# A two-layer stack: a recurrence re-ordered, its mixing sums moved to TensorE, its routing spread, and layer 1's indirect DMAs paced

## The chip, the cores and the metric

The kernel runs on one core of a Trainium2 chip. Its engines are TensorE (PE: matmuls; PEld: the loads of their stationary operands), VectorE (DVE), ScalarE (ACT), GpSimd (POOL, which also issues all indirect DMAs here) and SyncE (SP, which issues most other DMAs). The metric is the device time of one launch in microseconds, the median of several runs.

## The reference

Two layers. Each normalises x, runs an attention part, adds it to x through a gate, normalises again, sends each token through a mixture of experts, and adds that to x. The data are 2 batches of 1024 tokens of 128 features. Cut to what matters here, layer 0 is a recurrence with a decay that depends on the data, followed by a choice of one expert of 16:

```python
dxa = x_last - x                               # x_last: the token before
xm  = x + dxa * miu_x
miu = lambda_ + einsum(tanh(xm @ A_lora), B_lora)   # 5 mixes
w_in, k_in, v_in, r_in, g_in = x[None] + dxa[None] * miu
k, v, r = k_in @ Wk.T, v_in @ Wv.T, r_in @ Wr.T
g = silu(g_in @ Wg.T)
w = td_miu + tanh(w_in @ td_A) @ td_B
# per head and token:  y = r @ (S + u k v^T);  S = exp(-exp(w)) S + k v^T
yn  = normalise(y) * gamma + beta
x   = x + gate * ((yn * g) @ Wo.T)
h   = layernorm(x) * (1 + cb) + sb
x   = x + gate2 * expert[argmax(h @ router)](h)     # one of 16
```

Layer 1 is a linear attention over 16 heads of 32 features with three states (S_K, C_QV, G) that are multiplied by 0.99 per token, and a mixture in which each token takes two of four experts.

## The kernel before, in words

Everything is written by hand: one instruction list per engine, in program order, with semaphores between the engines. Nothing is scheduled by a planner, so the order of the work on an engine is the order of the code.

**Layer 0, the recurrence** (`rwkv_phase`). The 1024 tokens are cut into 8 chunks of 128, both batches together, and `steps` runs a `step(i)` on every engine for each chunk i, with a drain behind the last. In a step a product tree of 7 levels (m = 0 to 6) builds the decayed operands: DVE makes `tot` and half of `rl` (L673, L674), POOL half of `kl` (L837), ACT copies the other halves (L984, L986), and PE forms the scores between leaves of the tree (L1117, L1228, L1234). In the same step three neighbours are served. Chunk i+1 is prepared: PE transposes it (L1048), ACT scales it into `hT`, POOL takes the difference `dxa` (L751), PE makes the low-rank mixes (L1063, L1066), DVE scales them by `dxa` (`mix`, L507), POOL adds `hT` to each of the five (its own `mix`, L756), and PE projects the sums (`project`, L1071 to L1087). Chunk i-1 is finished: `statistics` and `normalise` of y on DVE (L541 to L550), the deviation `grs` on POOL by a power (L792), `transpose_heads`, `scale_heads`, `gated_heads` (POOL `zT`, L797), PE's `output` (L1135), and POOL's `add` to x. And the layer norm of chunk i-1 ahead of the experts (`moe_input`, L564 to L578, with POOL's `nrstd`) and the router's logits of chunk i-2 (L1141, L1148) follow.

At the end of a step DVE copies the leaves' scores (L706) into `att` (L711), does `moe_input`, and updates the state from `kv` (L725); PE does the products with `att` and the state (L1255, L1258) and `kv` (L1270). `keep_busy` (L1130) is matmuls on constants whose result is used by nobody.

**Routing.** DVE picks each token's expert (`chosen`, `one_hot`), PE counts ranks, `place_of` and `next_of` turn them into slots, and POOL sends each tile of tokens to its slots with one indirect DMA (`send`, L825; 16 of them). Layer 0's expert phase starts when the last has landed.

**Layer 1** (`layer1_phase`). 8 chunks of 8 units (4 heads x 2 batches). PE runs a unit's matmuls as `project` (L1723 to L1725), `token_major` (L1738 to L1748), `products` (L1761, L1767), `from_states` (L1786, L1792) and `from_chunk` (L1810 to L1835), most of them on tiles of 32 rows or columns. The end of `from_chunk` raises the semaphore `s_right`. DVE masks the products (`h_masked`, L2160). POOL, per chunk: two indirect gathers of layer 0's expert results (`gather_results`, L1298) and, for the routing of layer 1, four indirect sends (`send`, L2383). PE counts layer 1's ranks with four small matmuls (`rank`, L1801, L1803) inside `from_chunk`.

## Time and profile before

| | us |
|---|---|
| median of 3 runs (lowest to highest) | 721.62 (721.46 to 731.47) |
| the profiled execution | 727.13 |
| its span | 725.4 |
| PE busy in it | 661.4 |
| DVE, ACT, POOL busy in it | 421.7, 302.0, 260.1 |
| front part and recurrence with its drain | 0 to about 203 |
| layer 0's experts | about 203 to 256 |
| layer 1's attention | 256 to 557 |
| layer 1's experts | 557 to 725 |

The busy shares say that PE is the engine with the most to do, but they are means over four stages with different limits; the stages have to be read apart. In the timeline rows of a later section, a row is one group of neighbouring instructions of a line: its start, the time that it covers, engine, line, operation, output and input, how many, and in brackets the idle time of the engine just ahead of it and what ended that. A matmul on 32-bit numbers shows as two records. Columns named PEclk give the clock that was granted to TensorE, as a share of full speed.

### The profile page before, as it was taken

How to read it: one execution, taken by the hardware profiler on the slowest of the kernel's cores; microseconds unless marked ns; L12 is line 12 of the kernel's file. 1: busy time of each engine (PE TensorE's matmuls, PEld its weight loads, DVE VectorE, ACT ScalarE, POOL GpSimd, SP SyncE). 2: the span in 40 equal slices, each digit the busy share in tenths (PEclk: the TensorE clock that was granted, in tenths of full speed). 3: DMA queues.
4: the chain of work that ended last, by engine and by line, in shares of the span. 5: the costliest groups of instructions: out<-in, count | busy, mean ns of one | idle time of the engine just before them, and what ended most of it. 6: DMA issues, size and time to landing. Idle time of an engine off the chain costs nothing.

```text
span 725.4 us, 26346 instructions
## 1 busy us (share of the span) xinstructions
PE 661.4 (91%) x10918; PEld 557.0 (77%) x10918; DVE 421.7 (58%) x1384; ACT 302.0 (42%) x1017; POOL 260.1 (36%) x403
## 2 busy tenths in 40 slices
PE   5798999897679969999999999999999899999996
PEld 4476766665579958888878787878876699998995
DVE  3667777677534236586748484767764654444443
ACT  1446665532035224454535343444442353333321
POOL 2356566456600120132434342434242242222225
PEclk9679999987879989999999998999999899999998
DMA  7999000000076200000000000000130455767461
GB/s 186 318 328 242 3 3 2 3 9 19 26 204 194 62 8 4 12 4 18 8 21 7 18 11 17 12 18 11 38 122 22 143 202 197 249 200 245 146 233 58
DMA packets 50487, 65.68 MB, mean 91 GB/s; under 512 B 5169, under 2 KB 40209, under 8 KB 47425
## 3 DMA queue, kind: packets, MB, share of 16 engines
q1 hardware_dynamic: 44992, 57.22, 25.3%
q0 software_dynamic: 2912, 6.03, 2.5%
q8 instruction: 87, 1.43, 0.8%
q10 hardware_dynamic: 2464, 0.76, 0.5%
q14 instruction: 32, 0.25, 0.1%
HBM read 49.45 MB, written 18.87 MB: 94 GB/s over the span
## 4 chain that ended last, share of the span: by engine, by line
PE 58%; DVE 2%; issue 1%; DMA 1%; another core or an unknown queue 1%; ACT 0%; POOL 0%; SPq 0%; DVEq 0%; POOLq 0%
PE bank L1903 6%; PE quad L1761 6%; PE quad L1885 5%; PE quad L1887 5%; PE bank L1786 5%; PE pair L1723 3%; PE bank L1810 3%; PE bank L1823 2%; PE quad L1767 2%; PE pair L1725 2%; PE pair L1724 2%; PE bank L1826 2%; PE bank L1813 2%; PE pair L1748 2%; PE bank L1792 2%
## 5 line engine op out<-in xcount | busy, mean ns | idle before, releaser
L2160 DVE TENSOR_TENSOR h_masked<-quad,const 128x1536 f32<-128x1536 f32 (+2 forms) x66 | 112.5, 1704 | 69.0 <-PE quad L1767 47.3
L1997 ACT ACTIVATE f_sa<-quad 128x256 f32<-128x256 f32 (+1 forms) x115 | 40.1, 351 | 94.3 <-PE quad L1887 76.3
L2274 DVE TENSOR_TENSOR f_hid<-f_sa,quad 128x256 f32<-128x256 f32 (+1 forms) x115 | 43.0, 379 | 53.4 <-ACT f_sa L1997 52.1
L1885 PE MATMUL quad<-f_xT,wall 128*128 128x256 f32 (+1 forms) x190 | 51.1, 351 | 3.6 <-DVE f_hid L2274 3.6
L1903 PE MATMUL bank<-wall,f_hid 128*128 128x128 f32 x390 | 50.7, 277 | 1.1 <-DVE f_hid L2277 0.9
L1903 PEld LDWEIGHTS bank<-wall,f_hid 128*128 128x128 f32 x390 | 47.8, 192 | 3.6 <-DVE f_hid L2277 2.8
L2383 POOL DMA_INDIRECT moe_slots<-g_pay,g_slot x28 | 28.3, 1010 | 61.2 <-DVE g_pay L2128 42.5
L1887 PE MATMUL quad<-f_xT,wall 128*128 128x256 f32 (+1 forms) x190 | 50.1, 346 | 0.0
L1974 ACT ACTIVATE h_gT<-bank 128x128 f32<-128x128 f32 x64 | 17.7, 277 | 74.3 <-PE bank L1813 74.3
L1761 PE MATMUL quad<-h_qk 32*128 32x128 f32 x1024 | 47.7, 301 | 0.2 <-DVE h_masked L2160 0.2
L1786 PE MATMUL bank<-h_qk,h_state 32*32 32x128 f32 x1024 | 46.4, 274 | 1.3 <-issue 1.3
L1761 PEld LDWEIGHTS quad<-h_qk 32*128 32x128 f32 x1024 | 35.3, 190 | 10.7 <-issue 8.4
L1130 PE MATMUL bank<-const 128*128 128x256 f32 x134 | 37.7, 421 | 2.9 <-DVE sbw L479 2.9
L2349 POOL TENSOR_TENSOR h_added<-h_added,mod_row 128x128 f32<-128x128 f32 x16 | 7.2, 452 | 92.1 <-ACT h_added L1970 92.1
L2454 POOL DMA_INDIRECT moe_out<-f_y,f_token x31 | 30.2, 975 | 28.0 <-DVE f_y L2286 19.9
L1948 ACT ACTIVATE h_qk<-pair 128x256 f32<-128x256 f32 x64 | 24.5, 383 | 37.7 <-PE pair L1725 37.7
L837 POOL TENSOR_TENSOR kl<-kl,tot 128x128 f32<-128x128 f32 x56 | 25.0, 446 | 35.1 <-DVE state L725 12.5
L1885 PEld LDWEIGHTS quad<-f_xT,wall 128*128 128x128 f32 x190 | 32.1, 194 | 6.8 <-DVE f_hid L2274 3.8
L1887 PEld LDWEIGHTS quad<-f_xT,wall 128*128 128x128 f32 x190 | 34.0, 194 | 3.3
L1978 ACT ACTIVATE h_oT<-bank 128x128 f32<-128x128 f32 x64 | 17.7, 277 | 45.1 <-PE bank L1835 36.1
L1298 POOL DMA_INDIRECT e_yt<-moe_slots,slot_of_token x16 | 16.2, 1013 | 52.9 <-DMA moe_slots<-e_yg 49.4
L1786 PEld LDWEIGHTS bank<-h_qk,h_state 32*32 32x32 f32 x1024 | 25.7, 104 | 11.4 <-issue 3.2
(412 smaller groups left out, 1850.1 us busy)
## 6 DMA issues: line engine op xcount, KB each, us to landing
wall<-moe_w SPq DMA_DIRECT2D x23, 1088.0 KB, 5.1
moe_slots<-blank SPq DMA_DIRECT2D x2, 2112.0 KB, 24.4
wall<-in_experts_dram SPq DMA_DIRECT2D x1, 4120.0 KB, 22.1
e_w<-in_experts_dram SPq DMA_DIRECT2D x15, 257.5 KB, 2.9
moe_slots<-blank SPq DMA_DIRECT2D x1, 1984.0 KB, 10.2
moe_slots<-e_yg SPq DMA_DIRECT2D x7, 256.0 KB, 3.6
f_xg<-moe_slots SPq DMA_DIRECT2D x12, 132.0 KB, 4.4
moe_w<-in_moe_w_dram SPq DMA_DIRECT2D x1, 1408.0 KB, 8.0
```

Source lines behind the costliest of these rows:

```text
L837: pool.tensor_tensor(halves(kl[m + 1], m)[:, :, 0], halves(kl[m], m)[:, :, 0], per(tot[m], m)[:, :, 1:2].to_broadcast([P, N >> (m + 1), 1 ...
L1130: pe.matmul(bank[of][:, 0:N], cst("ident"), const[:, 0:N], start=True, stop=True)
L1761: last = pe.matmul(quad[:, h, a * P:(a + 1) * P], qk[q][head(h), 1 - a, :], qk[q][head(h), a, :], start=True, stop=True, tile_position=(h ...
L1786: pe.matmul(left[head(h), part * P:(part + 1) * P], states[k][head(h), (0 if part else 2 * D):(D if part else 3 * D)], qk[k][head(h), 1 - ...
L1885: pe.matmul(up_bank(n, f)[:, 0:s], w[:, F1 + TAIL1 + f * P:F1 + TAIL1 + (f + 1) * P], x_of(n)[:, 0:s], start=True, stop=True)
L1887: pe.matmul(up_bank(n, f)[:, T1:T1 + s], w[:, f * P:(f + 1) * P], x_of(n)[:, 0:s], start=True, stop=True).then_inc(f_up, 1)
L1903: pe.matmul(acc[k], hid[n % 2][:, f, cols], w[:, 2 * F1 + f * C:2 * F1 + (f + 1) * C], start=(f == 0), stop=False)
L1997: act.activation(sa[g % 3][:, 0:s], up_bank(n, f)[:, 0:s], ACT.Silu).then_inc(f_sa, 1)
L2160: dve.tensor_tensor(masked[k % 4][:, :, a * P:z * P], quad[:, :, a * P:z * P], cst("causal")[:, None, a * P:z * P].to_broadcast([P, HPG, ( ...
L2274: dve.tensor_tensor(hid[n % 2][:, f, 0:s], sa[g % 3][:, 0:s], up_bank(n, f)[:, T1:T1 + s], ALU.mult)\
L2383: pool.indirect_dma_start(out=t["moe1_slots"], out_offset=bass.IndirectOffsetOnAxis(ap=slot[:, b * 2 + k:b * 2 + k + 1], axis=0), in_=pay[ ...
L2454: pool.indirect_dma_start(out=t["moe1_out"], out_offset=bass.IndirectOffsetOnAxis(ap=token_of[n % 2][:, k:k + 1], axis=0), in_=yg[n % 2][: ...
```

## The change

Line numbers from here on are those of the file before unless the row is from the changed one. The change has five parts.

1. DVE updates the state ahead of the `att` copies, PE computes the product with the old state and `kv` ahead of the projection, and the y products come last in the step, behind the new state. A semaphore `s_y` now tells that y is done.
2. POOL's five additions of `hT` are gone. PE multiplies each weight with `hT` and with the scaled part and accumulates both.
3. The norms lie between the tree's levels: `moe_input` of chunk i-1 at the step's end becomes `moe_centred` and `moe_scaled` of chunk i-2 behind levels 0 and 2, the heads' `statistics` and `normalise` move behind levels 0 and 2, and POOL makes both deviations in one power of 6 columns, behind `dxa`. The steps that follow from them (heads' transposes, logits, gate, output) move one or two levels later.
4. Routing: `chosen` of the first group is spread over steps 2 to 5, `place_of(0)` is split over steps 6 and 7, and the first group's eight sends all stand at the end of step 7.
5. Layer 1: the rank matmuls write to another bank and stand behind `token_major`; each indirect DMA waits with `behind(i, k)` for the end of a unit, and gathers and sends stand at units 0, 1, 2, 3, 5 and 6 instead of together at a chunk's end.

```diff
 # DVE step
-                if tail:
-                    statistics(i - 1, 1 - q)
 ...
+                    if i >= 2 and m == 0:
+                        moe_centred(i - 2)
                     if tail and m == 0:
-                        normalise(i - 1, 1 - q)
+                        statistics(i - 1, 1 - q)
 ...
+                    if i >= 2 and m == 2:
+                        moe_scaled(i - 2)
+                    if tail and m == 2:
+                        normalise(i - 1, 1 - q)
 ...
+                if prepare:
+                    dve.wait_ge(s_kv, i + 1)
+                    for b in range(BATCH):
+                        dve.scalar_tensor_tensor(out=state[:, b, :], in0=state[:, b, :], scalar=tot[LEVELS][:, b:b + 1],
 ...
                 dve.wait_ge(s_leaf, i * 5 + 5)
                 for k in range(4):
 ...
+                if 2 <= i < 2 + BATCHES[0][1]:
+                    chosen(0, range((i - 2) * BATCH, (i - 1) * BATCH))
 ...
-                if tail:
                     moe_input(i - 1, 1 - q)
 # POOL
-            def mix(n):
-                for f in range(MIXES):
-                    pool.wait_ge(s_scaled, n * MIXES + (f + 1))
-                    pool.tensor_tensor(xx[:, f], xx[:, f], hT[:, :, 1:], ALU.add).then_inc(s_xx, 1)
 ...
+            def both_deviations(i):
+
+                here = slice(0, 4 + BATCH if i >= 2 else 4)
+                pool.wait_ge(s_gn, i * 8)
+                if i >= 2:
+                    pool.wait_ge(s_nst, i * 4 - 4)
+                pool.tensor_tensor(grs[:, here], gmv[:, here, 1], eps_both[:, here], ALU.add).then_inc(s_grs, 1)
+                pool.wait_ge(s_grs, i * 2 - 1)
+                pool.tensor_tensor(grs[:, here], grs[:, here], eps_pow[:, here], ALU.pow).then_inc(s_grs, 1)
 ...
-                    if tail and m == 0:
-                        deviation(i - 1, 1 - q)
-                    if tail and m == 2:
+                    if tail and m == 1:
+                        both_deviations(i)
+                    if tail and m == 3:
                         gated_heads(i - 1, 1 - q)
 ...
+                if i == CHUNKS - 1:
+                    moe_deviation(i - 1, 1 - q)
+                if i == CHUNKS - 1:
                     slots_of(0)
-                    send(range(0, 2))
-                if i == CHUNKS - 1:
-                    send(range(2, 6))
-                if tail:
-                    moe_deviation(i - 1, 1 - q)
+                    send(range(0, 6))
 # PE project
-                pe.matmul(bank[2][:, 0:N], wT[:, 0, :], xx[:, 1].rearrange(flat), start=True, stop=True)
+                pe.matmul(bank[2][:, 0:N], wT[:, 0, :], hT[:, :, 1:], start=True, stop=False)
+                pe.matmul(bank[2][:, 0:N], wT[:, 0, :], xx[:, 1].rearrange(flat), start=False, stop=True)
 # POOL, layer 1
+            def behind(i, k):
+
+                pool.wait_ge(s_right, i * PER + k - 1)
 ...
             def chunk(i, first=2, last=False):
                 if first >= 2:
                     ready(i - 2)
+                    behind(i, 0)
                     send(i - 2, 0, 0)
-                    pool.wait_ge(s_proj, i * PER + 4)
+                    behind(i, 1)
                     send(i - 2, 0, 1)
 ...
+                if i + 2 < CHUNKS:
+                    behind(i, 2)
+                    gather(i + 2, 0)
 ...
-                if i + 2 < CHUNKS:
-                    gather_results(pool, t, yt, slot0, i + 2, s_back)
 ...
                 elif first >= 2:
+                    behind(i, 6)
                     send(i - 2, 1, 1)
```

Three places of the order tell what the diff does not. The first is POOL in a middle step (chunk i+1's `dxa`, chunk i-1's `grs` and `zT`, the tree's `kl`). Before:

```order
L837 TENSOR_TENSOR kl<-kl_0,tot_0 128x128
L790 TENSOR_SCALAR grs<-gmv 128x4
L792 TENSOR_TENSOR grs<-grs,eps_pow 128x4
L837 TENSOR_TENSOR kl<-kl,tot 128x64x2
L751 TENSOR_TENSOR dxa<-hT 128x256
L837 TENSOR_TENSOR kl<-kl,tot 128x32x4
L797 TENSOR_TENSOR zT<-zT,gT 128x256
L837 TENSOR_TENSOR kl<-kl,tot 128x16x8
```

And the same place in the changed kernel:

```order
L897 TENSOR_TENSOR kl<-kl_0,tot_0 128x128
L897 TENSOR_TENSOR kl<-kl,tot 128x64x2
L804 TENSOR_TENSOR dxa<-hT 128x256
L843 TENSOR_TENSOR grs<-gmv,eps_both 128x6
L845 TENSOR_TENSOR grs<-grs,eps_pow 128x6
L897 TENSOR_TENSOR kl<-kl,tot 128x32x4
L897 TENSOR_TENSOR kl<-kl,tot 128x16x8
L857 TENSOR_TENSOR zT<-zT,gT 128x256
```

The power for `grs` now stands behind `dxa`, and so behind the transposed input, and the third and fourth level of `kl` stand behind the power. The second place is PE from the projection to the next step's start (`td_a`, `td_b`, `wT`: weights; `xx`: the scaled mixes; `v_sb,att`: the y products; `v_sb,ktm`: `kv`; `const`: `keep_busy`). Before:

```order
L1071 MATMUL quad<-xx,td_a 64x256
L1075 MATMUL quad<-xx,wT 128x256
L1077 MATMUL quad<-wT,xx 128x128 x2
L1081 MATMUL quad<-tw,td_b 128x256
L1084 MATMUL quad<-xx,wT 128x256
L1087 MATMUL quad<-xx,wT 128x256
L1255 MATMUL bank<-state,rl 128x128
L1258 MATMUL bank<-v_sb,att 128x64 x2
```

There the rest of the step follows: the same two rows for the other batch, four matmuls of `kv` (L1270) and five of `keep_busy` (L1130). In the changed kernel:

```order
L1325 MATMUL bank<-v_sb,ktm 64x64 x4
L1135 MATMUL quad<-hT,wT 128x256
L1136 MATMUL quad<-xx,wT 128x256
L1140 MATMUL quad<-wT,hT 128x128
L1141 MATMUL quad<-wT,xx 128x128
L1144 MATMUL quad<-tw,td_b 128x256
L1147 MATMUL quad<-hT,wT 128x256
L1148 MATMUL quad<-xx,wT 128x256
L1151 MATMUL quad<-hT,wT 128x256
L1152 MATMUL quad<-xx,wT 128x256
L1340 MATMUL bank<-v_sb,att 128x64 x4
L1196 MATMUL bank<-const 128x256 x5
```

The products that make the sums come in pairs (L1140 and L1141 once more for the other batch), `kv` has gone ahead of them, and the y products stand at the end, directly ahead of `keep_busy`. The third place is POOL from the last step into the drain (`nrstd`: the norm of chunk 6 ahead of the experts; `grs`: the heads of chunk 7). Before:

```order
L825 DMA moe_slots<-h_pay,slot_of_token 3968x128 x4
L808 TENSOR_SCALAR nrstd<-nmv 128x2
L810 TENSOR_TENSOR nrstd<-nrstd,eps_pow 128x2
L825 DMA moe_slots<-h_pay,slot_of_token 3968x128 x2
L790 TENSOR_SCALAR grs<-gmv 128x4
L792 TENSOR_TENSOR grs<-grs,eps_pow 128x4
```

And in the changed kernel:

```order
L868 TENSOR_SCALAR nrstd<-nmv 128x2
L870 TENSOR_TENSOR nrstd<-nrstd,eps_pow 128x2
L877 CAST slot_of_token<-r_slotf 128x4x2
L885 DMA moe_slots<-h_pay,slot_of_token 3968x128 x8
L850 TENSOR_SCALAR grs<-gmv 128x4
L852 TENSOR_TENSOR grs<-grs,eps_pow 128x4
```

All eight sends of the first group now stand between the norm of chunk 6 and the power for the heads of chunk 7; before, two of them went out in step 6, four ahead of that norm, and two between.

## Rows read from the trace of the kernel before

**Rows 1.** The page's first part: busy time, share of the span, instructions.

```profile
PE 661.4 (91%) x10918; PEld 557.0 (77%) x10918; DVE 421.7 (58%) x1384; ACT 302.0 (42%) x1017; POOL 260.1 (36%) x403
```

**Rows 2.** Windows by stage: us, busy us of each engine, granted clock, DMA.

```profile
26.00:47.00 21.00, 19.67 (x244) 13.35 (x243) 11.53 (x50) 9.92 (x34) 8.52 (x17) 0.54 0.98 307
...
82.00:99.00 17.00, 15.94 (x267) 11.81 (x266) 13.25 (x54) 10.82 (x38) 10.47 (x19) 1.00 0.01 2
...
116.20:135.70 19.50, 16.99 (x267) 12.42 (x266) 15.55 (x80) 10.99 (x38) 10.45 (x19) 0.96 0.01 3
135.70:160.50 24.80, 23.10 (x293) 17.45 (x292) 15.51 (x68) 10.30 (x36) 13.22 (x22) 0.82 0.02 7
```

**Rows 3.** Timeline of DVE in step 3, from its first row to the next step's.

```profile
81.97 0.17 DVE L483 COPY hT<-hT 128x2 f32<-128x2 f32 x1
...
84.75 1.10 DVE L550 TENSOR_SCALAR yn<-bank,gmv,grs 128x64 f32<-128x64 f32 x4 [1.23 <-POOL grs L792]
...
91.12 2.04 DVE L507 SCALAR_TENSOR_TENSOR xx<-quad,lamb,dxa 128x256 f32<-128x256 f32 x5
...
99.06 0.17 DVE L483 COPY hT<-hT 128x2 f32<-128x2 f32 x1
```

**Rows 4.** Timeline of PE in step 3.

```profile
80.97 2.43 PE L1130 MATMUL bank<-const 128*128 128x256 f32 x10
...
93.62 0.70 PE L1075 MATMUL quad<-xx,wT 128*128 128x256 f32 x2 [0.49 <-POOL xx L756]
94.16 0.61 PE L1077 MATMUL quad<-wT,xx 128*128 128x128 f32 x4
```

**Rows 5.** Timeline of POOL in step 3.

```profile
83.69 1.03 POOL L792 TENSOR_TENSOR grs<-grs,eps_pow 128x4 f32<-128x4 f32 x1
...
91.74 3.02 POOL L756 TENSOR_TENSOR xx<-xx,hT 128x256 f32<-128x256 f32 x5
...
97.13 0.73 POOL L810 TENSOR_TENSOR nrstd<-nrstd,eps_pow 128x2 f32<-128x2 f32 x1
```

**Rows 6.** Timeline of PE: pauses ahead of step 0 and in step 6.

```profile
25.51 2.04 PE L1130 MATMUL bank<-const 128*128 128x256 f32 x4 [2.85 <-DVE sbw L479]
...
148.50 1.24 PE L1063 MATMUL quad<-lh,b_pad 32*128 32x256 f32 x8 [1.70 <-DVE gT L512]
```

**Rows 7.** Timeline of POOL from step 7 to the last send.

```profile
171.09 0.97 POOL L825 DMA_INDIRECT moe_slots<-h_pay,slot_of_token  x1 [0.31 <-issue]
...
177.57 0.72 POOL L810 TENSOR_TENSOR nrstd<-nrstd,eps_pow 128x2 f32<-128x2 f32 x1
...
181.25 1.04 POOL L792 TENSOR_TENSOR grs<-grs,eps_pow 128x4 f32<-128x4 f32 x1
...
199.22 0.95 POOL L825 DMA_INDIRECT moe_slots<-h_pay,slot_of_token  x1 [0.30 <-issue]
```

**Rows 8.** Timeline of DVE in the drain: the last chunk's heads.

```profile
183.95 1.09 DVE L550 TENSOR_SCALAR yn<-bank,gmv,grs 128x64 f32<-128x64 f32 x4
```

**Rows 9.** Timeline of PE in layer 1: first matmuls of five units.

```profile
360.82 0.73 PE L1761 MATMUL quad<-h_qk 32*128 32x128 f32 x16
...
364.67 0.73 PE L1761 MATMUL quad<-h_qk 32*128 32x128 f32 x16
...
372.86 0.85 PE L1761 MATMUL quad<-h_qk 32*128 32x128 f32 x16
...
479.78 0.73 PE L1761 MATMUL quad<-h_qk 32*128 32x128 f32 x16
...
486.57 0.73 PE L1761 MATMUL quad<-h_qk 32*128 32x128 f32 x16
```

**Rows 10.** Timeline of POOL around that unit, and a chunk later.

```profile
363.63 1.08 POOL L1298 DMA_INDIRECT e_yt<-moe_slots,slot_of_token  x1 [0.15 <-issue]
...
411.46 0.99 POOL L2383 DMA_INDIRECT moe_slots<-g_pay,g_slot  x1 [6.20 <-DVE g_pay L2128]
```

**Rows 11.** Timeline of PE's weight loads behind that last DMA.

```profile
412.76 0.17 PEld L1792 LDWEIGHTS bank<-h_qk,h_state 32*32 32x32 f32 x6 [0.54 <-issue]
```

More of the change, by code:

```diff
@@ L1854, in step @@
                     token_major(i, k)
+                m = routed(i, k, "rank")
+                if m is not None:
+                    pe.wait_ge(s_ac, i * PER + k + 1)
+                    rank(m)
                 if (i, k) == COUNT:
@@ L2419, in chunk @@
                     payload(i - 1)
+                if i + 2 < CHUNKS:
+                    behind(i, 5)
+                    gather(i + 2, 1)
                 if last:
```

212 lines of the change are left out of this document (130 added, 82 removed).

## The prediction

> **What bounds the kernel now.** First the page's busy part: PE is busy 661 of 725.4 us [rows 1], so a change pays where PE waits, or where its clock is low. The profiled execution took 727.13 us, 5.5 above the median of 721.62, with 1.7 outside the span. I make the sum against 727.13 and carry the difference over to the median, since nothing in the trace says where the 5.5 lie.
>
> Second the windows by stage [rows 2]. In a middle step of the recurrence, 82 to 99 us, PE is busy 15.94 of 17.0 and at full clock; there is hardly room on it. The first step (26 to 47) has a granted clock of 0.54 and step 6 one of 0.82. Steps 1 to 4 fill the 69.2 us from 47.0, the end of step 0, to 116.2, the start of step 5, or 17.3 each; step 5 takes 19.5 and step 6 24.8.
>
> Third the timeline of step 3. DVE starts it at 81.97 (call this T0), waits 1.23 us for POOL's power before it normalises y, begins the mix at 91.12, T0+9.15, and starts the next step at 99.06, 7.94 later [rows 3]. So two stretches are to be costed: T0 to the mix, and the mix to the next T0. On PE the only wait in the second is 0.49 us on POOL's additions [rows 4], which take 3.02 us for five [rows 5].
>
> Fourth, layer 1. A unit goes from one L1761 to the next, 3.85 us [rows 9]. The unit behind two gathers and a send takes 8.19, and the last of the four units of that kind 6.79 [rows 9]. The first gather of the triple, at 363.63, started while the unit before it was ending, and the next L1761 came on time at 364.67 [rows 9, 10]. A DMA at 411.46, among a unit's small matmuls, is followed by a hole of 0.54 in the weight loads, which ends at 412.76 [rows 10, 11].
>
> **The change, part by part.**
>
> *State first, y last.* PE finishes y at the very end of the step. Before, its `keep_busy` began 1.0 us ahead of T0 [rows 3, 4]; now it can begin only behind y, about T0+0.15. Its 2.43 us and the transpose and scaling of the next input follow, so `hT` comes at about T0+3.7 and POOL's `dxa` at T0+4.35, 1.2 later than now.
>
> *Norms between the levels.* The power stands behind `dxa`. A power of 2 columns takes 0.73 and one of 4 takes 1.03 [rows 5], hence 1.35 for 6. With 0.4 for the addition ahead of it the deviation is there at T0+6.1 instead of T0+2.75. DVE then does `moe_scaled` (0.6) and normalises (1.1): T0+7.75, against T0+3.9 now [rows 3]. From there to the mix it took 5.27 us, over the heads' transpose, ACT's scaling, POOL's `zT`, the rest of `kl`, ACT's copies and PE's mixes; two of the levels in it are now done earlier, so I take 4.2. The mix starts at T0+11.95, 2.8 later than before. Of this, 1.15 is the late start of PE, 1.35 is `dxa` and its wait ahead of the power, and the rest the wider power and the norm for the experts. Late next are two levels of `kl`, which queue behind the power on POOL, and `zT` behind them.
>
> *The sums on PE.* Four matmuls of 256 columns and four halves, which is five such matmuls more per step; one takes 0.45 (`keep_busy`, ten records in 2.43 less the last's tail) to 0.54 (from 93.62 to 94.16) [rows 4], together 2.3 to 2.7. So PE has at least 18.3 us of work in a step that took 17.1: it is the floor in any case. The second stretch, once DVE-bound (7.94), is now PE's. It needs 2.0 from the mix to the projections (93.62 - 91.12 less the wait of 0.49 [rows 3, 4]), one product more with `td_a` (0.5), the state's product and `kv`, which now come ahead of the projections (by their columns 0.95 together), nine projections at 0.47 (4.25), and y (0.5): 8.2 us. POOL's 3.02 us and DVE's norm at the end are gained but were beside other work, except for 0.49 and 0.7. The step becomes 11.95 + 8.2 = 20.15.
>
> Steps 2 to 4 take three times that, step 1 some 0.9 less (no norm for the experts yet: 19.25), together 79.7 against 69.2 [rows 2]: +10.5. Step 5 held all of `chosen` in one piece, 19.5 [rows 2], which is now spread over four steps beside PE: +0.7.
>
> *Routing.* Step 6 took 24.8 at a mean clock of 0.82 [rows 2], with a pause of 1.70 on PE behind DVE's bulk `place_of(0)` [rows 6]. Split, I take 21.5: -3.3. In step 7, which began at 160.5, the power for chunk 6's norm ended at 178.3, T0+17.8 [rows 2, 7]; the step grows by 2 as the others do, so it ends at about T0+20. Behind it now stand eight sends in a row, each 0.97 + 0.31 = 1.28 [rows 7], 10.3 together, and behind them the power for chunk 7's heads: it ends at T0+31.5, where it was T0+21.8 (181.25 + 1.04). Before, DVE took up chunk 7's heads only at 183.95, T0+23.4 [rows 8], after its own routing work, so that 1.6 of the 9.7 is slack: +8.2 in the heads, and as much in all that follows from them up to the last send, which was at 199.22 [rows 7]. Nothing covers it: the experts wait for the last send.
>
> *Step 0.* Its clock of 0.54 follows a wait of 2.85 us ending at 25.51 [rows 6]. The doubled projection, 2.3 to 2.7 us longer and without its wait on POOL of 0.5, fills nearly 2 us of it. If the clock then stays up, step 0, which took 21.0 against the 17.3 of a middle step that has more to do [rows 2], falls by 4 to 5. If it falls all the same, the added matmuls cost twice the time, some 4 to 5 us of them less what the 2.85 covered: up to +1. The wait left, 0.9, is shorter than either pause of rows 6, which speaks for staying up, but no row has such a case: I take -2, between the ends.
>
> Recurrence and drain: 10.5 + 0.7 - 3.3 + 8.2 - 2 = +14.1.
>
> *Layer 1.* The rank matmuls cost 0.55 wherever they are, and their new wait is on something long done. With `behind`, DMAs start when a unit's `from_chunk` ends, which is where the one at 363.63 started that left no hole [rows 9, 10]. A unit behind a triple costs 8.19 - 3.85 - 0.55 = 3.8 too much in the first and 2.4 in the last of four [rows 9]; with the two between like the first, about 14. The two pairs of gathers in the early chunks make one such step each, so I take 0.9 for each; the single sends that fall among small matmuls, one to two in each of five chunks, leave 0.54 each [rows 11], and I take half of them. Bounds: 0, if the holes only move, to 20. I take 14 + 1.8 + 1.7 = 17.5, as the row with a DMA at a unit's start is the nearest.
>
> **Sum:** +14.1 - 17.5 = -3.4. 727.1 becomes 723.7, and the median 718.2: **718**.
>
> **The rivals.**
>
> *A, the chain is shorter than I think.* If the late power is covered, each step is bound by PE alone: 18.3, so +4.0 for steps 1 to 4, -1.2 for step 5, and -5 for step 6. With +8.2 and -4.5 that is +1.5, and with 17.5 from layer 1 it gives 705.6. For it: the change takes 3 us off POOL and 2.5 off the end of DVE's step. Against: POOL's order puts the power behind `dxa` without a choice. Chance 0.20.
>
> *B, slower: the clock falls in every step.* The new front has a wait on PE between the early scores and the heads' transpose, which comes only after T0+7.75. If the clock falls behind it, each of steps 1 to 5 pays what step 0 pays now, 21.0 - 17.3 = 3.7: +18.5, which gives 736.5. What decides is whether the granted clock of these steps reads like that of step 0 [rows 2]. Against: with 18.3 us of work in 20.15 the waits of PE sum to only 1.9 us, in two or three pieces. Chance 0.14. By the Trainium skill ("TensorE: Matmul & The Clock Gate", the section on HAM oscillation) waits between bursts of matmuls can throttle the clock again in each turn of a loop. The trace agrees where its pauses are long [rows 6]; steps 1 to 4 show none of it.
>
> *C, slower or same: pacing brings nothing.* The holes in the weight loads then have another cause, or each DMA makes one wherever it stands. Layer 1 stays as it is, and 721.6 + 14.1 gives 735.7. For it: single DMAs leave holes too [rows 11]. Against: the DMA at 363.63 leaves none [rows 9, 10]. Chance 0.10. By the Trainium skill ("Runtime: NRT & Kernel Launch", the section on instruction fetch mechanics) a sequencer fetches its next instructions by a DMA queue of its own, and this hides behind the time of issue. By that rule the spacing of POOL's DMAs should not matter to PE; the hole of 0.54 behind one of them, with "issue" as the cause [rows 11], disagrees with it as far as a trace can.
>
> *D, the change does not do what it says*, because the waits left keep the old order of events: 721, within 2%. Chance 0.06.
>
> My forecast has the remaining 0.50: between 710 and 727, from layer 1's gain of 14 to 20, step 0 at +1 or -4.5, and the sends' 8.2 with or without a low clock.
>
> **Numbers.** The range of 8 in 10 runs from 703, below A, to 737, above B and C. Two per cent is 14.4 us, 707.2 and 736.0, about what a measurement of this kernel can tell from no change: its three runs differ by 10. Faster by over 2%: 0.16 of A and 0.06 of the forecast, 0.22. Slower: 0.10 of B, 0.05 of C and 0.02 of the forecast, 0.17. Within 2%: 0.61.
>
> **What would show it.** In the changed profile: DVE's wait ahead of `yn` named POOL's power and near 3 us; steps 1 to 5 near 20; no wait on POOL's sums on PE; PE as the end of the second stretch. Step 0's granted clock decides its term. The eight sends in a row, and `grs` behind them, show the drain's 8 us. In layer 1 the units behind DMAs should be near 4.4 or below, without three holes in a row. The forecast is wrong if steps 1 to 5 stay near 17 to 18 (A), if PE's clock reads about 0.5 in them (B), or if holes of 0.5 stay behind each paced DMA (C).

## The result, and the profile after

The changed kernel takes **735.68 us** (median of 10 runs, 731.13 to 739.05), the kernel before 725.21 (10 runs, 721.46 to 731.47). The ratio is 1.0128, with an interval of 1.0087 to 1.0170: slower by 1.3%, which lies clear of the noise and below the 2% of the bounds. The forecast was 718, half a per cent faster. The time lies inside the range, but the sign was wrong. The profiled execution of the changed kernel took 740.07, longer than any of the ten runs; its span is 738.3, so the two traces differ by 12.9 where the medians differ by 10.5.

Where that lies is read at two points of the traces. The first is the read of the experts' inputs, which waits for the last send of layer 0:

```profile
241.28 2.67 SPq L1429 DMA_DIRECT2D e_xg<-moe_slots  x5
```

Before, the last send of layer 0 ended at 200.17 [rows 7]; in the changed kernel it ends at 238.03, 37.9 later. The row above stood at 203.38 before. From it to the end of the span it was 522.0 us and is 497.0 now. So the recurrence and its drain lost 37.9 and layer 1 gave 25 back. Both signs of the forecast's two terms were right (+14.1 and -17.5), and both sizes were too small; the error in the first was the larger.

The windows by step, with the columns of [rows 2] (us, busy us of PE, PEld, DVE, ACT and POOL with instruction counts, granted clock, DMA), say what the steps do:

```profile
25.70:43.40 17.70, 14.48 (x251) 10.87 (x250) 11.46 (x50) 9.12 (x33) 5.54 (x11) 0.90 1.01 314
...
89.70:113.60 23.90, 22.72 (x281) 16.88 (x280) 13.59 (x61) 11.04 (x39) 6.97 (x13) 0.79 0.01 2
113.60:137.40 23.80, 22.62 (x280) 16.79 (x279) 13.55 (x60) 10.93 (x39) 6.96 (x12) 0.78 0.01 2
```

A middle step takes 23.9 instead of 17.0, and its granted clock is 0.79 instead of 1.00 [rows 2]. PE's busy time of 22.7 is no more work than was forecast (18.3): it is work at a lower clock. (In busy_twice, below, where the clock stays up, the same step has 19.8 us of it, with 1.8 of filling.) Step 0 is the other way round, 17.7 at 0.90 where it was 21.0 at 0.54. Step 1 took 22.4 (forecast 19.25) and is a case of its own: PE pauses 1.91 us in the middle of the projections, for a cause that the profile gives only as "issue" (PE waited for nothing that it shows), and the clock falls at 61.4, behind that pause:

```profile
60.56 0.27 PE L1140 MATMUL quad<-wT,hT 128*128 128x128 f32 x1 [1.91 <-issue]
```

The timeline of DVE in step 4 cuts the step as the prediction did:

```profile
113.56 0.17 DVE L485 COPY hT<-hT 128x2 f32<-128x2 f32 x1 [3.56 <-ACT eg L1004]
...
119.59 0.77 DVE L582 SCALAR_TENSOR_TENSOR h_pay<-h_pay,grs,sbw 128x128 f32<-128x128 f32 x2 [0.92 <-POOL grs L845]
120.29 1.09 DVE L553 TENSOR_SCALAR yn<-bank,gmv,grs 128x64 f32<-128x64 f32 x4
...
126.61 2.05 DVE L509 SCALAR_TENSOR_TENSOR xx<-quad,lamb,dxa 128x256 f32<-128x256 f32 x5 [1.33 <-PE quad L1122]
...
137.45 0.17 DVE L485 COPY hT<-hT 128x2 f32<-128x2 f32 x1 [3.56 <-ACT eg L1004]
```

T0 to the mix is 13.05 us (forecast 11.95, before 9.15), the mix to the next T0 10.84 (forecast 8.2, before 7.94). The wait on POOL's power is there, but with 0.92, where the prediction looked for near 3; DVE's longer waits are on PE (1.33 ahead of the mix) and on what follows PE (3.56 ahead of T0). The power itself ended at T0+6.0, the normalisation at T0+7.8, both as forecast. So up to there the chain of the prediction held to 0.1 us, and then it lost 1.1 us before the mix and 2.6 behind it.

What happened between is in PE's rows of the same step and in windows of one microsecond over it:

```profile
120.42 0.44 PE L1207 MATMUL quad<-const,h_pay 128*128 128x128 f32 x2
121.43 0.44 PE L1190 MATMUL bank<-const,yn 128*128 128x128 f32 x2 [0.57 <-DVE yn L553]
121.81 0.39 PE L1183 MATMUL pair<-rl,kl 64*32 64x32 f32 x32
122.13 0.62 PE L1214 MATMUL quad<-router,r_hT 128*128 128x16 f32 x4
123.33 1.22 PE L1201 MATMUL bank<-wT,zT 128*128 128x128 f32 x4 [0.58 <-POOL zT L857]
124.49 1.23 PE L1119 MATMUL quad<-lh,b_pad 32*128 32x256 f32 x8
```

```profile
121.00:122.00 1.00, 0.57 (x33) 0.40 (x34) 0.91 (x6) 0.69 (x3) 0.00 (x0) 1.00 0.00 0
122.00:123.00 1.00, 0.75 (x36) 0.61 (x18) 0.12 (x2) 1.00 (x5) 0.45 (x1) 0.94 0.00 0
123.00:124.00 1.00, 0.67 (x3) 0.67 (x4) 0.83 (x3) 0.53 (x3) 0.87 (x3) 0.50 0.00 0
...
132.00:133.00 1.00, 1.00 (x3) 0.82 (x3) 0.94 (x5) 0.00 (x0) 0.00 (x0) 0.50 0.00 0
133.00:134.00 1.00, 1.00 (x9) 0.89 (x9) 0.83 (x8) 0.00 (x0) 0.00 (x0) 0.94 0.00 0
```

PE waits 0.57 us for the normalised y and, 1.3 us later, 0.58 for POOL's `zT`. Near 122.9, 0.1 us into the second wait, the granted clock falls from 1.00 to 0.50, that is from 2.4 to 1.2 GHz, and it is back near 133. The eight matmuls of L1119 cover 1.23 us, where the same ones at full clock (step 1) cover 0.71. Steps 2, 3 and 5 show the same two waits (0.53 to 0.58 us) and the same fall 0.1 us into the second. This is rival B, in its place. Against the 20.2 that the step takes at full clock (busy_front, below) it costs 3.7, which is also B's price; that the two agree is luck, since B took its 3.7 from step 0, which has less to do and ran nearly all of its 21 us at half clock, where here it is 10 us of the step.

The end of the recurrence, POOL's rows first:

```profile
207.30 1.24 POOL L885 DMA_INDIRECT moe_slots<-h_pay,slot_of_token  x1 [0.88 <-POOL slot_of_token L877]
...
217.79 1.05 POOL L852 TENSOR_TENSOR grs<-grs,eps_pow 128x4 f32<-128x4 f32 x1
...
237.08 0.96 POOL L885 DMA_INDIRECT moe_slots<-h_pay,slot_of_token  x1 [0.30 <-issue]
```

and PE's in the same stretch (`const` is `keep_busy`):

```profile
220.03 0.69 PE L1190 MATMUL bank<-const,yn 128*128 128x128 f32 x2 [5.75 <-DVE yn L553]
220.51 3.62 PE L1196 MATMUL quad<-const 128*128 128x256 f32 x8
223.93 1.06 PE L1201 MATMUL bank<-wT,zT 128*128 128x128 f32 x4
```

The eight sends stand in a row from 207.3, and the power for chunk 7's heads ends at 218.84, 33.0 us after the start of step 7 (185.8); forecast was 31.5. The last send ends 52.2 after that start, where it was 39.7 before and 47.9 was forecast. Part of the rest is again the clock. It is at 0.50 from 200 to 225, and PE's wait of 5.75 us for the heads lies in that stretch; the four `keep_busy` matmuls ahead of the heads' output take 3.62 us, where they took 1.89 before:

```profile
185.38 1.89 PE L1130 MATMUL quad<-const 128*128 128x256 f32 x8
```

From the heads' transpose (L1190) to the end of the output (L1201) it is 4.96 us, and was 2.62.

Layer 1 is the reverse. Nearly every unit in it is on its regular time. PE's first matmuls of three units and the DMA that starts between them:

```profile
404.53 0.73 PE L1832 MATMUL quad<-h_qk 32*128 32x128 f32 x16
408.38 0.73 PE L1832 MATMUL quad<-h_qk 32*128 32x128 f32 x16
413.12 0.73 PE L1832 MATMUL quad<-h_qk 32*128 32x128 f32 x16
```

```profile
407.57 0.98 POOL L2454 DMA_INDIRECT moe_slots<-g_pay,g_slot  x1 [7.02 <-PE bank L1902]
...
411.42 1.08 POOL L2454 DMA_INDIRECT moe_slots<-g_pay,g_slot  x1 [2.88 <-PE bank L1902]
```

3.85 and 4.74 are lengths of an undisturbed unit (the second has the output projection in it; with the rank matmuls it is 4.20). From the first L1761 (L1832 here) to the last it was 281.3 us before, and 257.3 now: 24.0 less, against 17.5 in the sum.

Part of these 24 us, too, is the clock. Before, it fell to 0.50 behind the first three of the four triples (two gathers and a send), for 3.4, 3.4 and 6.8 us from 369.8, 407.3 and 444.8 on; over the unit of 8.19 us [rows 9] its mean is 0.81. Now it reads 1.00 from 313 to 563. Some 13.6 us at half clock are worth up to 6.8 (an estimate: half of them); the rest is left to the holes, which mid_unit, below, shows by themselves.

### The profile page after: what moved, and what is told of

Same layout as the page of the kernel before. It is cut to its first block, busy times and chain, and to the rows that moved or that the text cites. A ratio compares the mean times of both kernels' runs of the same rounds, so it can differ in the third digit from the quotient of the medians.

```text
span 738.3 us, 26490 instructions
## 1 busy us (share of the span) xinstructions
PE 677.6 (92%) x11014; PEld 579.1 (78%) x11014; DVE 421.8 (57%) x1385; ACT 302.9 (41%) x1017; POOL 234.1 (32%) x353
## 4 chain that ended last, share of the span: by engine, by line
PE 55%; DVE 2%; another core or an unknown queue 1%; DMA 1%; issue 1%; ACT 0%; POOL 0%; SPq 0%; DVEq 0%; POOLq 0%
PE bank L1974 6%; PE quad L1832 6%; PE quad L1956 5%; PE quad L1958 5%; PE bank L1857 4%; PE pair L1794 3%; PE bank L1880 3%; PE quad L1838 2%; PE pair L1796 2%; PE pair L1795 2%; PE bank L1890 2%; PE pair L1819 2%; PE bank L1893 2%; PE bank L1883 2%; PE bank L1976 1%; PE quad L1961 1%
## 5 line engine op out<-in xcount | busy, mean ns | idle before, releaser
L1832 PE MATMUL quad<-h_qk 32*128 32x128 f32 x1024 | 47.3, 299 | 0.0
L1832 PEld LDWEIGHTS quad<-h_qk 32*128 32x128 f32 x1024 | 35.0, 188 | 9.5 <-issue 7.5
L1857 PE MATMUL bank<-h_qk,h_state 32*32 32x128 f32 x1024 | 41.1, 274 | 0.0
L2542 POOL DMA_INDIRECT moe_out<-f_y,f_token x31 | 30.3, 978 | 29.2 <-DVE f_y L2357 20.6
L1196 PE MATMUL bank<-const 128*128 128x256 f32 x134 | 34.7, 397 | 1.2 <-DVE sbw L481 1.2
L1794 PE MATMUL pair<-h_hT,hla_wq 128*128 128x128 f32 x128 | 30.7, 323 | 2.5 <-POOL h_hT L2414 1.8
L1857 PEld LDWEIGHTS bank<-h_qk,h_state 32*32 32x32 f32 x1024 | 23.9, 104 | 7.8
L2028 ACT ACTIVATE h_kqt<-pair 128x256 f32<-128x256 f32 x64 | 24.8, 387 | 9.3 <-PE pair L1819 9.3
## 6 DMA issues: line engine op xcount, KB each, us to landing
moe_slots<-blank SPq DMA_DIRECT2D x2, 2112.0 KB, 23.9
wall<-in_experts_dram SPq DMA_DIRECT2D x1, 4120.0 KB, 21.9
```

Of the source, the lines that this page charges most:

```text
L1196: pe.matmul(bank[of][:, 0:N], cst("ident"), const[:, 0:N], start=True, stop=True)
L1794: pe.matmul(proj[:, 0:P], W["q"][:, cols], hT[b][:, :], start=True, stop=True)
L1832: last = pe.matmul(quad[:, h, a * P:(a + 1) * P], qk[q][head(h), 1 - a, :], qk[q][head(h), a, :], start=True, stop=True, tile_position=(h ...
L1857: pe.matmul(left[head(h), part * P:(part + 1) * P], states[k][head(h), (0 if part else 2 * D):(D if part else 3 * D)], qk[k][head(h), 1 - ...
L2542: pool.indirect_dma_start(out=t["moe1_out"], out_offset=bass.IndirectOffsetOnAxis(ap=token_of[n % 2][:, k:k + 1], axis=0), in_=yg[n % 2][: ...
```

## The experiments

Eleven kernels were run. The times of the kernel before in the same sessions were 727.0, 728.6 and 726.5 us in the median. Where a profile is read, the step lengths are those from one of DVE's `hT` copies to the next; steps 6 and 7 end where DVE takes up the statistics that follow.

### Layer 1 alone

The changed `layer1_phase` (and all behind it), on the recurrence of before.

```diff
+                    behind(i, 0)
                     send(i - 2, 0, 0)
-                    pool.wait_ge(s_proj, i * PER + 4)
+                    behind(i, 1)
                     send(i - 2, 0, 1)
...
-                gather_results(pool, t, yt, slot0, i + 2, s_back)
```

> The recurrence and routing of before, with layer 1 of the change (rank matmuls moved, indirect DMAs behind unit ends). Theory: layer 1 alone gains what the two traces differ by from the first L1761 to the last, 281.3 - 257.4 = 24 us, so 725 becomes 701. Rival: the gain hung on the changed recurrence, which hands over its data later and in another order; then part of the holes come back and the time lies above 710.

706.37 us (4 runs), ratio 0.9687 (0.9609 to 0.9766): 20.6 less. The time lies between the theory's 701 and the rival's 710; the trace decides. The units are as in the changed kernel, 258.4 us from the first L1761 to the last, 22.9 less than before, so the gain does not hang on the recurrence. In the recurrence, in which nothing was changed, step 2 took 23.74 in this trace:

```profile
46.27:63.21 16.94, 16.03 (x262) 11.49 (x261) 13.35 (x54) 10.59 (x36) 10.38 (x19) 1.00 1.13 329
63.21:86.95 23.74, 21.93 (x266) 16.00 (x265) 13.50 (x55) 11.09 (x39) 10.51 (x19) 0.69 0.35 77
```

It was 17.65 at a clock of 1.00 in the trace of before. Both have a pause on PE at the same matmuls, put down to "issue", 0.80 us in the trace of before and 1.80 here, and here the clock falls during it:

```profile
72.53 0.37 PE L1117 MATMUL pair<-rl,kl 64*32 64x32 f32 x26 [0.80 <-issue]
```

```profile
72.51 0.48 PE L1117 MATMUL pair<-rl,kl 64*32 64x32 f32 x26 [1.80 <-issue]
```

What makes the pause longer in one execution than in the other is not shown. So the recurrence of before can lose the clock in a middle step, and the runs of the kernel before fit that: beside layer1_only they go from 720.8 us at a mean granted clock of 0.955 to 738.5 at 0.921.

### The place of a DMA, or its distance to others

As layer1_only, but a paced DMA waits for the next unit's products.

```diff
             def behind(i, k):
-                pool.wait_ge(s_right, i * PER + k - 1)
+                pool.wait_ge(s_row, i * PER + k + 3)
```

> As layer1_only, but each paced indirect DMA waits for the end of the next unit's products instead of the unit's end, so it is as far from its neighbours as there, but starts among the small matmuls. Theory (the place counts): a hole of about 0.55 us in the weight loads stands behind each of the some 30 paced DMAs again, and the time is 10 to 16 above layer1_only, 711 to 717. Rival (only the distance between DMAs counts): same time as layer1_only, 701.

727.35 us, ratio 1.0041 (0.9991 to 1.0090): no gain at all is left, and 21.0 more than layer1_only, above the range that the theory gave. From the first L1761 to the last it is 282.1 us, with 0.6 to 0.9 more in each unit that has a DMA. The clock reads 1.00 from 287 to 557, so here it is the holes alone. In PE's rows the unit that began at 389.48 takes 5.42 us instead of 4.74:

```profile
389.48 0.73 PE L1762 MATMUL quad<-h_qk 32*128 32x128 f32 x16
...
394.90 0.73 PE L1762 MATMUL quad<-h_qk 32*128 32x128 f32 x16
```

with a DMA at 390.74 on POOL and a hole in the weight loads, 1.3 us after it began:

```profile
390.74 0.98 POOL L2384 DMA_INDIRECT moe_slots<-g_pay,g_slot  x1 [7.34 <-PE quad L1768]
```

```profile
392.06 0.14 PEld L1820 LDWEIGHTS bank<-h_masked,h_vt 128*32 128x32 f32 x3 [0.52 <-issue]
```

Each of the 36 indirect DMAs from 293 to 557 has such a hole behind it, of 0.47 to 0.56 us; in the changed kernel none of the same 36 has one of 0.35 or more. So distance alone is worth nothing here: a DMA that starts while PE issues the small matmuls costs its hole, and one that starts at the unit's end costs none. This also settles rival C: pacing brings something, but by its phase. What in the chip makes the hole was not measured.

### The clock, filled with two matmuls

The changed kernel, with PE's two waits of the middle steps filled.

```diff
                     if tail and m == 3:
+                        keep_busy(1)
                         transpose_heads(i - 1, 1 - q)
...
+                    if prepare and tail and m == 4 and i != CHUNKS - 2:
+                        keep_busy(1, 3)
```

> The changed kernel with one keep_busy matmul ahead of the heads' transpose and one ahead of their output in each middle step, 0.45 us each, in two waits of 0.57 and 0.58 us of PE. Theory: the granted clock falls to half behind these two waits and costs 3.7 us a step; filled, the clock stays up, steps 1 to 5 go from 22.4 to 23.9 down to 20.2, and the time from 735.7 to some 718. Rival: the steps are long because the chain behind the late power is long, and the low clock is a by-product (or falls all the same): 735 to 738.

722.44 us (10 runs), 13.2 less than the changed kernel and 4 above the theory's 718; ratio to the kernel before 0.9970 (0.9924 to 1.0017). The profiled execution, at 731.66 the slowest of the ten, shows both lengths side by side. The first row is step 1, the others are steps 3 and 4, with the same work in both:

```profile
47.26:71.24 23.98, 21.23 (x275) 15.69 (x275) 11.24 (x47) 10.73 (x37) 6.50 (x12) 0.88 1.13 304
...
92.06:112.23 20.17, 19.50 (x284) 14.48 (x284) 13.80 (x60) 11.03 (x39) 6.93 (x12) 1.00 0.01 2
112.23:135.31 23.08, 22.41 (x284) 16.37 (x284) 13.88 (x60) 11.03 (x39) 6.93 (x12) 0.85 0.01 2
```

At a clock of 1.00 a step takes 20.1 to 20.2 (steps 3 and 5), to 0.05 what the sum had (20.15); where the clock falls (step 4, at 0.85) it takes 2.9 more. The fall in step 4 stands at 123.3, behind a third, unfilled wait of 0.45 us (on ACT, ahead of L1119), which the other steps have too; the one in step 1 stands behind a pause of 2.36 us put down to "issue", as in the changed kernel. The rival, that the chain itself is 23.9 long, is out. Which of the two filled waits matters more was not tried.

### The same, filled twice

```diff
-                        keep_busy(1)
+                        keep_busy(2)
                         transpose_heads(i - 1, 1 - q)
...
-                        keep_busy(1, 3)
+                        keep_busy(2, 3)
```

> busy_front with two keep_busy matmuls instead of one at both places, 0.9 us more per step on PE. Theory: in busy_front three of the five middle steps ran at full clock (20.1 to 20.8 us) and two fell (23.1, 24.0); with more filling all five stay up and take 20.5 to 21, so the time lies 2 to 5 below busy_front's 722.4, at 717 to 720. Rival: filling has no more to give, each step only grows by 0.5 to 0.9: 723 to 727.

725.80 us, ratio 1.0001 (0.9959 to 1.0043). Steps 2 to 5 all ran at full clock, at 20.17 to 20.19:

```profile
103.98:124.16 20.18, 19.81 (x288) 15.38 (x288) 13.72 (x60) 11.04 (x39) 6.92 (x12) 1.00 0.01 3
```

T0 to the mix is 12.19 and the mix to the next T0 is 7.99; step 1, without a pause in it, takes 19.36. The first half of the theory held (steps 2 to 5 all up, and shorter than expected), the second did not: the median is 3.4 above busy_front, though the intervals of the two ratios overlap. In the profile 4.3 us more than in busy_front lie between the start of step 6 and the read of the experts' inputs (81.4 against 77.1). Step 6 has only the first of the two fillings, and the same two waits of 0.60 and 0.45 us are left in it in both kernels; the clock fell there to 0.50 in this trace and stayed at 1.00 in that of busy_front. Why is open.

### The power ahead of `dxa`

On busy_front.

```diff
-                    if prepare and m == 1:
-                        difference(i + 1)
                     if tail and m == 1:
                         both_deviations(i)
+                    if prepare and m == 1:
+                        difference(i + 1)
```

> busy_front with the power for both norms ahead of dxa on POOL. Theory: the power ends 0.9 us earlier in the step, but dxa, and with it the low-rank mixes, come 1.3 later, so that the mix starts within 0.5 us of where it did: 721 to 724, steps at full clock still 20. Rival: the power behind dxa is the chain that sets the mix; then each step at full clock is 0.9 shorter, 19.2, and the time 717 to 719.

726.34 us, ratio 0.9997 (0.9957 to 1.0036); steps 2 to 5 take 20.79, all at full clock with one matmul in each wait, 0.6 longer than those of busy_front at full clock. The rival is out, and the theory was a little too narrow: the mix starts at T0+12.8, 0.7 later than in busy_front. So the power behind `dxa` is the better of the two orders. The prediction put 1.35 us of the later mix down to `dxa` ahead of the power; that is not a loss of the order, since `dxa` later makes the mixes later, and both hang on the late input.

### The sums back on POOL

On busy_twice: POOL's five additions restored, each projection once.

```diff
+                if prepare:
+                    mix(i + 1)
...
-                pe.matmul(bank[3][:, 0:N], wT[:, 2, :], hT[:, :, 1:], start=True, stop=False)
-                pe.matmul(bank[3][:, 0:N], wT[:, 2, :], xx[:, 3].rearrange(flat), start=False,
+                pe.matmul(bank[3][:, 0:N], wT[:, 2, :], xx[:, 3].rearrange(flat), start=True,
                           stop=True).then_inc(s_proj, 1)
```

> busy_twice (all middle steps at full clock, 20.17) with POOL's five additions back and the projections on the sums again, each once; the new order of state, norms and y stays. Theory: the second stretch is PE's, and five matmuls of 0.47 less make it some 2 us shorter, against waits on POOL's sums of 0.5 to 1: steps of 18.5 to 19, and 725.8 becomes 717 to 720. Rival: POOL's sums, 3 us, now stand between the mix and the projection where nothing covers them, and the step stays at 20.

711.14 us (4 runs), ratio 0.9811 (0.9741 to 0.9880), 14.7 less than busy_twice and more than expected. A step takes 17.92:

```profile
98.94 0.17 DVE L486 COPY hT<-hT 128x2 f32<-128x2 f32 x1 [0.99 <-ACT eg L1013]
...
110.26 2.05 DVE L510 SCALAR_TENSOR_TENSOR xx<-quad,lamb,dxa 128x256 f32<-128x256 f32 x5 [0.60 <-PE quad L1131]
...
116.86 0.17 DVE L486 COPY hT<-hT 128x2 f32<-128x2 f32 x1 [0.96 <-ACT eg L1013]
```

The stretch behind the mix is 6.60 instead of 7.99, and the one ahead of it 11.32 instead of 12.19, since PE's `keep_busy` now begins 0.58 ahead of T0 instead of behind it. The matmuls that add the sums cost 2.25 us in each step, all of it on the path. POOL's 3 us are covered: PE's rows have no wait on them here. Of the re-ordering without them, some 0.6 us per step remain as a loss against the 17.3 of before; the step still holds the 1.8 us of filling, and what in it makes the loss was not taken apart. Nor was it tried whether the clock stays up without the filling once the sums are back on POOL.

### The sends ahead of the norm

The changed kernel, with POOL's order at the end of step 7 altered.

```diff
                 if i == CHUNKS - 1:
-                    moe_deviation(i - 1, 1 - q)
-                if i == CHUNKS - 1:
                     slots_of(0)
                     send(range(0, 6))
+                if i == CHUNKS - 1:
+                    moe_deviation(i - 1, 1 - q)
...
             def send_first(n, q):
-                send(range(6, 8))
+                pool.nop(nofuse=True)
 
             def send_second(n, q):
+                send(range(6, 8))
```

> The changed kernel with the first group's sends moved on POOL: six ahead of the deviation for the norm of chunk 6, the last two behind the power for chunk 7's heads. Theory: the eight sends ahead of that power are what makes the drain long; the power then ends some 9 us earlier, the last send comes 43 to 44 us after the start of step 7 instead of 52.2, and 735.7 becomes 727. Rival: the drain is long because chunk 7's own chain (heads, norm, logits, ranks) is long, and the sends lie beside it: the last send stays within 2 us, 734 to 736.

731.83 us, ratio 1.0046 (1.0011 to 1.0082), 3.9 less than the changed kernel (ratio 1.0128). The last send ends 47.9 us after the start of step 7 instead of 52.2. Theory and rival were each half right. The power was ready 7.1 us earlier in the step (at T0+25.9), but DVE then took up chunk 7's heads late, behind the logits of chunk 6:

```profile
206.65 1.03 POOL L852 TENSOR_TENSOR grs<-grs,eps_pow 128x4 f32<-128x4 f32 x1
```

```profile
209.09 0.26 DVE L623 MAX8 r_mx<-quad 128x8 f32<-128x16 f32 x2 [2.93 <-PE quad L1215]
...
210.06 1.09 DVE L553 TENSOR_SCALAR yn<-bank,gmv,grs 128x64 f32<-128x64 f32 x4
```

and the deviation of chunk 6 came 1.8 later in the step, since the sends now stand ahead of it.

### The routing alone

On layer1_only: `chosen` spread over steps 2 to 5, ranks kept, `place_of(0)` at the end of step 6, six sends in step 7 ahead of the deviation.

```diff
-                        if i == CHUNKS - 2:
-                            place_of(0)
+                        if i == CHUNKS - 2:
+                            keep_ranks()
...
-                if i == CHUNKS - 3:
-                    chosen(0, range(8))
-                    one_hot(0)
...
+                if 2 <= i < 2 + BATCHES[0][1]:
+                    chosen(0, range((i - 2) * BATCH, (i - 1) * BATCH))
```

> layer1_only with the routing of the change in the old recurrence: chosen spread over steps 2 to 5, ranks copied out of PSUM in step 6, place_of(0) behind the att copies, the first six sends in step 7 ahead of the deviation for the norm. Theory: steps 5 and 6 lose the bulk work (19.5 and 24.8 before) and come near 18 and 20 with the clock up, 5 to 7 us, 706.4 becomes 700. Rival: the work is only moved to the ends of steps 2 to 6, which are bound by DVE there: 705 to 708.

706.00 us (4 runs), ratio 0.9703 (0.9624 to 0.9781), the same as layer1_only: the rival's time. But not for its reason. Step 5 took 18.0 and step 6 21.7, 4.6 less together than in the trace of before; step 7 (19.9 against 18.8) and the drain (24.8 against 20.8 up to the end of the last send) gave 5.1 back. PE waits 4.52 us at the start of the drain for the norm of chunk 6, which the sends delay, and then the drain runs at half clock:

```profile
175.20 0.69 PE L1149 MATMUL quad<-const,h_pay 128*128 128x128 f32 x2 [4.52 <-DVE h_pay L579]
...
182.83 3.62 PE L1138 MATMUL quad<-const 128*128 128x256 f32 x8
```

### Kept busy at the drain

On routing_spread, and, with five matmuls, on layer1_only.

```diff
             def drain(n, q):
+                keep_busy(8, 3)
                 transpose_h(n - 1)
```

> routing_spread with eight keep_busy matmuls (3.6 us) at the start of the drain, where PE waits 4.5 us for the norm of chunk 6 and the clock then falls. Theory: the drain's own matmuls, 8 us at half clock there, run at full clock, and the last send comes 3 to 4 us earlier: 706.0 becomes 702 to 703. Rival: the drain waits on DVE and POOL, not on PE: 705 to 707.

> layer1_only with five keep_busy matmuls (2.3 us) at the start of the drain, where PE waits 2.2 to 3.5 us. Theory: the clock stays up and the drain is 1 us shorter: 705. Rival: no difference, 706.4.

701.20 us (4 runs), ratio 0.9650 (0.9563 to 0.9737), and 703.19 us (4 runs), ratio 0.9707 (0.9628 to 0.9785). The first came 4.8 lower than without (3 to 4 expected), the second 3.2 (1 expected); with four runs each that differ by 6 us among themselves, neither difference is clear of the noise by itself. The traces show it at its place: from DVE's first statistics in the drain to the end of the last send it is 19.9 us instead of routing_spread's 24.8, and 19.2 instead of layer1_only's 20.9. Both kernels are faster than the kernel before and than the changed one.

### The wait ahead of step 0

The kernel before, with the last two projections of the front made three times.

```diff
+                for _ in range(2 if n == 0 else 0):
+                    pe.matmul(bank[3][:, 0:N], wT[:, 2, :], xx[:, 3].rearrange(flat), start=True, stop=True)
                 pe.matmul(bank[3][:, 0:N], wT[:, 2, :], xx[:, 3].rearrange(flat), start=True,
```

> The kernel before, with two projections of the front repeated twice (four more matmuls of 256 columns, about 2 us, into the same place), which fill most of PE's wait of 2.85 us ahead of step 0. Nothing else is changed. Theory: the wait makes the clock of step 0 fall; filled, step 0 goes from 21.1 to about 17.7 as in the changed kernel, 725 becomes 721.8. Rival: the gain of step 0 in the changed kernel is from its new order (state first, sums on PE); then no change, 725.

The time settles nothing: 725.82 to 738.93 us in four runs, median 732.45. In the profile step 0 takes 18.92 us at a granted clock of 0.73, instead of 21.07 at 0.54, so filling that wait is worth 2.2 there, less than the 3.4 of the changed kernel. The wait left is nearly the same in both (1.12 here, 1.18 there), and the clock still fell within step 0 in both, for 10 us here and for 3.4 there. In the same trace step 2 fell to 0.71 and took 23.83, behind a pause of 1.91 us put down to "issue", as in layer1_only, which hides the gain in the total:

```profile
25.92:44.84 18.92, 15.86 (x244) 10.58 (x243) 11.61 (x51) 9.87 (x35) 8.48 (x16) 0.73 0.99 303
...
61.78:85.61 23.83, 21.92 (x268) 15.87 (x267) 12.99 (x55) 11.19 (x39) 10.55 (x19) 0.71 0.42 91
```

## Why the prediction was wrong, by its own steps

| term | forecast | measured, trace against trace |
|---|---|---|
| step 0 | -2 | -3.4 |
| steps 1 to 5 | +11.2 | +29.1 |
| step 6 | -3.3 | -0.3 |
| step 7 and drain | +8.2 | +12.6 |
| layer 1 | -17.5 | -24.0 |
| sum | -3.4 | +12.9 (with -1 elsewhere) |

**The step that failed is the clock in the sum for steps 1 to 5.** The sum took all of PE's work there at full clock, 20.15 a step, and the steps took 23.9 at 0.79. The case was named as rival B with its place (PE's waits ahead of the heads' transpose), and then given 0.14, because the waits that the sum left on PE came to only 1.9 us in pieces, while the falls that the trace of before showed stood behind pauses of 1.70 and 2.85 [rows 6]. That was reading a limit out of two cases. In the changed kernel the clock fell at the second of two waits of less than 0.6, 1.3 us apart, in each of steps 2 to 5. The runs busy_front and busy_twice show that the waits are the cause: with the same chain and the waits filled, a step that stays up takes 20.17. In power_first, with POOL's order altered and the waits filled, all four of these steps stay up too. Steps 1 to 5 account for 17.9 of the 23.8 by which the recurrence was missed, some 15 of it in steps 2 to 5 and some 3 in step 1, where the pause put down to "issue" stands ahead of the fall. A fall in step 6, at 174, accounts for most of the 3.0 there; that step took 21.9 in busy_front at full clock (21.5 forecast). That B's 736.5 is so near the 735.68 is in part luck: what the drain and step 6 added beyond it, layer 1 gave back.

**The chain itself held, but for one remark.** T0 to the mix was forecast as 11.95 and measured as 12.19 at full clock, the second stretch as 8.2 and 7.99, the step as 20.15 and 20.18; that the whole agrees to 0.03 is luck, as the two parts miss by 0.24 and 0.21 in opposite directions, with 1.8 us of filling in the waits. That the sums on PE lie on the path and are not paid for by POOL's relief held too; their price per step, 2.25 measured with sums_on_pool, where PE does not wait for the sums, lies at the lower end of the 2.3 to 2.7. The remark is the one on POOL's order of power and `dxa`: power_first was slower by 0.6 a step.

**The drain** was undersized by 4.4. The power behind eight sends came 33.0 after the start of step 7 instead of 31.5: 0.4 because that step grew by more, and 1.0 because a cast of the slots and a wait of 0.88 stand ahead of the first send, which the sum left out. Behind the power, PE's work from the heads' transpose to their output took 2.3 more at half clock; the sum had taken it as before. sends_first gives 4.3 back, so at least that much of the drain's loss of 12.6 is shown to be the sends' place; the rest was not taken apart.

**Layer 1** was undersized by 6.5. The forecast took the DMAs that start among small matmuls at half of their holes, 1.7 in all, and three of the four units behind a triple at 3.8. In the trace of before the four cost 4.0, 4.1, 4.8 and 2.6 against a unit of 4.20 with the rank matmuls in it (these cost 0.35, not the 0.55 that the prediction took without a row), 15.5 together; the two pairs 0.9 and 1.3; and the remaining 6 or so lie in units with single sends. It also took the 8.19 of a unit for the DMAs' holes alone, where the clock fell behind the first three triples; behind the fourth, of 2.6, it did not. Behind each triple stand three holes of 0.6, so that the reading that its first DMA, at 363.63, left none holds only for the rows right behind that DMA. The main reading was right: mid_unit gives the same 24 back as soon as the start is moved by 2.1 us, half a unit (from 0.8 ahead of the first matmuls of the products to 1.3 behind them). By the Trainium skill ("Runtime: NRT & Kernel Launch", the section on instruction fetch mechanics) fetch hides behind issue. The prediction made of it that the spacing of POOL's DMAs should not matter to PE; layer1_only, with 0.9687, disagrees with that.

**Step 0** kept its clock better than the middle value taken, 0.90 in place of 0.54; that its wait was the cause is only partly borne out, since filling most of it alone, in step0_clock, gave 2.2.

Rival A (steps bound by PE alone at 18.3) did not occur, nor C or D.

By the Trainium skill ("TensorE: Matmul & The Clock Gate", the section on a second failure mode, psum-queue depth-cycling) short but frequent idles of PE between groups of matmuls can make the clock go back and forth between its two levels. The trace agrees: 0.50 for ten of 23.9 us in each of steps 2 to 5.

## What to carry to other kernels

A wait that is put on TensorE is to be priced twice, once by its length and once by what its work costs at half clock behind it; where one matmul on constants fits into the wait, it is the cheapest test of which of the two is paid. Work that is moved from an idle engine to TensorE is free only if TensorE is not what ends the stage: here 3 us of a covered GpSimd became 2.25 us of path in each step. And where a transfer disturbs another engine, its phase within that engine's work can count for everything and its distance to the next transfer for nothing, as here; so try the start at a boundary of the unit first.

## What the runs showed of the hardware

The granted clock of TensorE fell to half 0.1 us into the second of two waits of 0.53 to 0.58 us with 1.3 us of other matmuls between them, in each of steps 2 to 5. One matmul of 0.45 us in each of them kept it up in three of these four steps in the trace of busy_front and in all four in that of power_first; two in each, in all four in that of busy_twice. It can go either way behind the same waits. In step 6, 0.60 and 0.45 us were followed by a fall in busy_twice and by none in busy_front. In step 3 of the recurrence of before, 0.57 and 0.49 us were followed by none in the trace of before, and 0.56 and 0.50 by a fall in that of mid_unit, where the clock fell at the end of the second:

```profile
94.03 1.22 PE L1075 MATMUL quad<-xx,wT 128*128 128x256 f32 x2 [0.50 <-POOL xx L756]
```

This row took 0.70 us at full clock [rows 4]. Early in the recurrence most traces also show a pause of PE that the profile puts down to "issue", and its length differs between executions of the same instructions: 0.80, 1.01 and 1.80 us in step 2 of before, mid_unit and layer1_only, with the clock down in the last.

An indirect DMA issued by GpSimd left a hole of 0.47 to 0.56 us in TensorE's weight loads, ending 1.3 us after its start, when TensorE was in matmuls of 32 rows or columns (all 36 in mid_unit), and none of 0.35 or more when it started at the end of a unit, ahead of the projections of 128 by 128 (the changed kernel). The profile puts the hole down to "issue"; the runs do not say what of the DMA makes it.
